# Fewer dummy products around the first transpose of a cross-attention and feed-forward kernel

**Trace summary.** How to read it: one execution, slowest core, us unless ns; L and a number is a source line. 1 busy time by engine, 2 the same in 40 slices (tenths; PEclk the granted TensorE clock), 3 DMA queues, 4 the chain that set the end, 5 groups by cost and what they waited for, 6 DMA issues and landing times.

```text
span 77.1 us, 1612 instructions; the slowest of 8 cores (76.1 to 77.1 us)
## 1 busy us (share of the span) xinstructions
PE 68.8 (89%) x464; PEld 56.0 (73%) x465; DVE 47.7 (62%) x128; ACT 34.0 (44%) x86; POOL 22.3 (29%) x40
## 2 busy tenths in 40 slices
PE   1999999969849599999999999999999999986960
PEld 0332863658748379989989899999897969965940
DVE  2431238764799969959589799598400175746850
ACT  1500292550593992956939839915111036014010
POOL 4360019029610100100101005502988800531000
PEclk9999999999999999999999999999999999999999
DMA  0899999992000000000000000000000000000000
GB/s 0 223 170 276 310 293 354 307 321 81 0 13 0 4 0 0 0 0 0 0 8 0 0 0 0 0 0 0 8 8 0 0 0 8 0 0 0 0 0 15
DMA packets 1804, 4.63 MB, mean 60 GB/s; under 512 B 220, under 2 KB 516, under 8 KB 1796
## 3 DMA queue, kind: packets, MB, share of 16 engines
q1 hardware_dynamic: 1652, 4.26, 18.9%
q10 hardware_dynamic: 144, 0.27, 1.5%
HBM read 4.50 MB, written 0.03 MB: 59 GB/s over the span
## 4 chain that ended last, share of the span: by engine, by line
PE 75%; DVE 12%; issue 8%; POOL 1%; DVEq 0%; ACT 0%; POOLq 0%; ACTq 0%
PE probsT L803 9%; PE probsT L883 9%; PE scores L768 7%; PE scores L770 6%; PE scores L769 6%; PE attn L768 5%; PE attn L770 5%; PE attn L769 5%; PE attn L879 4%; PE scores L782 4%; PE scores L871 3%; PE probsT L895 2%; DVE part_max L550 2%; PE attn L911 2%; DVE pT_lo L573 2%
## 5 line engine op out<-in xcount | busy, mean ns | idle before, releaser
L432 ACT CAST pT_hi<-probsT 128x512 fp32r<-128x512 f32 x21 | 11.8, 594 | 13.4 <-PE probsT L803 13.4
L550 DVE TENSOR_REDUCE part_max<-scores 128x1 f32<-128x512 f32 (+1 forms) x21 | 13.9, 678 | 5.7 <-PE scores L794 4.7
L441 ACT ACTIVATE probs<-scores,neg_max 128x512 f32<-128x512 f32 (+1 forms) x21 | 14.1, 691 | 2.3 <-DVE neg_max L555 2.3
L573 DVE TENSOR_TENSOR pT_lo<-probsT,pT_hi 128x512 fp32r<-128x512 f32 x21 | 13.7, 683 | 0.2
L803 PE MATMUL probsT<-ident,probs 128*128 128x128 f32 x84 | 11.3, 273 | 0.9 <-DVE pT_lo L573 0.9
L803 PEld LDWEIGHTS probsT<-ident,probs 128*128 128x128 f32 x84 | 9.8, 141 | 1.8 <-issue 1.1
L351 POOL TENSOR_SCALAR inv_rows<-ones,inv_sum 128x128 f32<-128x128 f32 x7 | 2.6, 371 | 25.1 <-DVE inv_sum L566 25.1
L768 PE MATMUL scores<-ctxT_hi,qk_hi 128*128 128x512 f32 (+1 forms) x18 | 8.0, 444 | 1.3 <-ACT probs L441 1.2
L883 PE MATMUL probsT<-dense 128*128 128x512 bf16 x20 | 7.6, 535 | 1.7 <-DVE dense L631 1.6
L879 PE MATMUL attn<-ones 128*128 128x128 f32 x64 | 7.9, 280 | 0.0
L768 PE MATMUL attn<-pT_hi,ctx_hi 128*128 128x256 f32 (+1 forms) x24 | 7.9, 330 | 0.0
(11 more groups left out here) (137 smaller groups left out, 114.8 us busy)
## 6 DMA issues: line engine op xcount, KB each, us to landing
ctx<-in_ctx SPq DMA_DIRECT2D x1, 768.0 KB, 9.5
ffn<-in_ffn SPq DMA_DIRECT2D x1, 768.0 KB, 12.1
wk<-in_wk SPq DMA_DIRECT2D x2, 256.0 KB, 5.2
ctxT<-in_ctxT SPq DMA_DIRECT2D x2, 256.0 KB, 5.5
wv<-in_wv SPq DMA_DIRECT2D x1, 512.0 KB
wo<-in_wo SPq DMA_DIRECT2D x1, 512.0 KB
wq<-in_wq ACTq DMA_DIRECT2D x1, 260.0 KB, 3.4
wq<-in_wq SPq DMA_DIRECT2D x1, 256.0 KB, 6.8
```

The source lines that it names most:

```text
L432: nc.scalar.copy(pT_hi[:, c, rows_of(t)], probsT[:, c, :]).then_inc(pT_hi_ready, 1)
L441: nc.scalar.activation(probs[:, t % PROBS, c0:c1], scores[:, k, 0:c1 - c0], ACT.Exp, bias=neg_max[:, t:t + 1], accum_out=part_sum[:, t, k: ...
L550: dve.tensor_reduce(part_max[:, t, k:k + 1], scores[:, k, 0:c1 - c0], AX.X, ALU.max).then_inc(maxima_found, 1)
L573: dve.tensor_tensor(pT_lo[:, c, rows_of(t)], probsT[:, c, :], pT_hi[:, c, rows_of(t)].bitcast(F32), ALU.subtract).then_inc(pT_lo_ready, 1)
```

**Timings so far.**

- time, median of 3 runs: 78.87 us (78.63 to 79.05)
- the profiled execution's own time: 78.65 us
- its span (slowest core, core 2): 77.1 us
- PE busy in the span: 68.8 us, 89%
- DVE, ACT, POOL busy: 62%, 44%, 29%
- granted clock of TensorE on the page: 9 of tenths in every slice
- share of PE in the chain that ended last: 75%

**Task.**

```python
x = x + xattn(layernorm(x), ctx_1024, Wq, Wkv, Wo, g_in, g_out, null_kv)
x = x + ffn(layernorm(x), w_gate, w_up, w_down)
# xattn: q = stable_layernorm(x, g_in) @ Wq ; k, v = split(context @ Wkv)
#        k, v = null key / value put ahead ; sim = (q * 64 ** -0.5) @ k.T
#        out = softmax(sim) @ v ; out = stable_layernorm(out @ Wo, g_out)
# ffn:   bitlinear(silu(bitlinear(x, w_gate)) * bitlinear(x, w_up), w_down)
```

**Patch.** The number of dummy products ahead of the transpose goes from twelve to nine, and that between the transpose and the queries from two to one. Nothing else differs.

```diff
-WARM, WARM_X, WARM_LAST, WARM_QUERIES, WARM_NORM, WARM_Y, WARM_HIDDEN = 12, 2, 4, 3, 18, 1, 13
+WARM, WARM_X, WARM_LAST, WARM_QUERIES, WARM_NORM, WARM_Y, WARM_HIDDEN = 9, 1, 4, 3, 18, 1, 13
```

**Effect.** Change in run time: +2.8%.

The kernel got slower: 81.19 us median (80.65 to 81.59) against 78.80 us (78.63 to 79.05), a ratio of 1.0277 with a 95% interval of 1.0212 to 1.0343. The profiled execution took 81.03 us.

The account below looks back on a forecast made before the run. TensorE was taken as the bound at the start, by its dummy products on some cores only. The slowest core, then core 3, takes 76.8 - 0.15 = 76.65 against 77.1 us: 0.45 gained, 78.87 to 78.4 us, range 77.9 to 79.5.

Parts of the forecast that it names:

- Nine products end at about 5.6 us, and early cores' transposes move ahead: Ahead of the transpose: core 2's moves from 6.82 to about 5.6 us, about 0.8 gained; cores 5, 6, 7 gain 0.4 to 0.7.
- the up to 0.4 us that the lower clock was to take back: On core 2, behind its earlier transpose: the next products run at the lower clock, giving back up to 0.4 us.
- The core whose input lands last gains nothing ahead of the transpose and sets the time: Ahead of the transpose on core 3: no gain, so it becomes the slowest core, at 76.65 us against 77.1.
- Taking a product from behind the transpose gives 0.15 us: Between transpose and queries: queries wait for xnT, written about 0.25 us before they started, less 0.1 of signalling: 0.15 gained.
- What follows the transpose keeps its duration: From the queries to the end: no change counted in the sum, core 3's 76.8 us less only 0.15.
- The way to end slower, at about 80.7 us: Idle TensorE holds one core at 1.2 GHz; queries and query-key products, 2.4 us, take up to twice that; slower: chance 0.21.

**Why the prediction was wrong.**

The main cause: with nine dummy products ahead of the transpose instead of twelve, TensorE stands idle for 1.16 to 1.35 us on five of eight cores until the normed input is written, and those cores then do their queries, query-key products or first scores at 1.2 GHz instead of 2.4. From the start of the transpose to the end they take 71.3 to 72.5 us where every core of the kernel before takes 70.2 to 70.3. With nine ahead and two behind, the whole loss was there (ratio 1.0263); with twelve ahead and one behind, the ratio was 0.9995 (0.9967 to 1.0024), though four of that kernel's ten executions took 80.0 to 81.5 us and are not in the ratio.

Step by step:

- *Nine products end at about 5.6 us, and early cores' transposes move ahead.* Right in the main. They end at 5.1 to 5.6, and three cores began the transpose at 5.90 to 5.93 us and finished at 76.1 to 76.2 us. The gain was forecast for a core that is free to start the transpose at 5.6 us, but all three waited 0.30 to 0.33 us for the input. Of the up to 0.4 us that the lower clock was to take back, 0.1 showed: their queries start 0.91 to 0.96 us after the transpose, against 0.87 at full clock.
- *The core whose input lands last gains nothing ahead of the transpose and sets the time.* Right in kind, wrong in size. The forecast took the latest input from a single execution, with a transpose at 6.58 us; the slowest core's started at 6.95, 0.13 us behind the slowest core's of before. The input landed later in this execution (VectorE's statistics of it start at 3.16 to 4.21 us, before at 2.79 to 3.84), and the latest transpose began at 7.18 us with two products behind it instead of one, at 7.03 with four. So even with 70.2 us behind it the slowest core would have taken 77.15 us, and the 0.45 us of gain would not have come.
- *Taking a product from behind the transpose gives 0.15 us.* It gives nothing. The queries start 0.87 us after the transpose with two products behind it (6.58 and 7.45 us on a core of the kernel before) and with one (6.72 and 7.59 with twelve ahead and one behind). The scaled copy of the input, which the queries read, is written 0.25 us before they start, and the sum took 0.1 of that for signalling and the rest for waiting behind the second product. But where TensorE visibly waits for the copy, the whole 0.25 us passes (written at 7.29, queries at 7.54 on a core of the changed kernel), so none of it was that product's. The term was 0.15 us and measured 0.
- *What follows the transpose keeps its duration.* This is the step that failed. The sum takes a late core's 76.8 us of before, less 0.15, so it puts what the idle time does to the clock at nothing. It was taken from cores of the kernel before, of which none was idle for more than 0.26 us ahead of the transpose; the sum carried it over to cores that would be idle for over 1 us, and gave 78.4 us. The term it left out measured 2.3 us on the slowest core, and it is nearly all of the loss of 2.4 us.
- *The way to end slower, at about 80.7 us: a core held at 1.2 GHz through its queries and query-key products.* This is what happened, at 81.2 us. Queries of 1.93 us against 1.07 and query-key products at about 1.7 times their length are that mechanism. It was given a chance of 0.21 as the accident of one core; two of the eight cores were held so and three more lost the clock in the other form below, all five that waited over 1 us; with eight cores and the slowest one counting, one is enough. It also reached further than priced: the first score products ran at half speed too (1.94 us against 1.10 for two).
- *One form was not thought of.* On three cores the clock had risen, as their transposes of 0.24 us show, and fell afterwards, to a granted 0.50 from 9.4 us until 12.8 us on one of them. That cost 1.1 to 1.4 us, where a clock that had not risen cost 2.3.

Rival explanations: a late input alone is not it, since a core of the kernel with twelve ahead and one behind, whose transpose began at 6.72 us after 0.23 us of idle time, ended at 76.9 us, where a core of the changed kernel with its transpose at 6.75 after 1.16 us ended at 78.3. The number of dummy products is not it either: with all of them in place, and the input's transfer issued behind another so that TensorE was idle for 1.39 to 2.90 us, every core took 71.3 to 72.9 us from the transpose to the end. More dummy work behind the idle time did not repair the kernel: with nine ahead and four behind it took 81.6 us, although four of its five cores that were idle for 0.99 us or more kept 70.2 to 70.3 us from the transpose to the end. The second half of the change may have a smaller part. With twelve products ahead (in one kernel the last three of them released by the mean of the input) and one behind, 7 of 14 executions had a core or two with a fallen clock, and took 80.0 to 81.5 us; the kernel before, with two behind, had one such in 25. No trace shows how the second product guards the clock, so this stays open.

The Trainium skill says in "TensorE: Matmul & The Clock Gate", section "What's actually happening", that "the default state is throttled, and activity releases the throttle". By that rule the dummy products are what buys the clock, and the trace agrees: nine dummy products took 4.00 us on six cores of the changed kernel, 0.44 us each, and 3.48 us on the one whose clock rose earliest, at 4.4 us. The same section says that the window over which activity is judged is free-running and isn't reset by the kernel's start, so that the point of change moves. Here it moved from core to core: on the kernel before, where all cores started their twelve products at 1.6 us, these took from 4.17 to 5.28 us.

**What to carry to other kernels.**

Dummy products ahead of a wait cost their time on cores where they outlast it, and on the other cores they cost nothing and keep the clock up: before removing some, look at the cores on which the awaited data comes last, and count the idle time that would be left there, not the time saved on the others. When all cores must finish, price the clock for the worst core, and take that core's wait from more than one execution, with both forms of loss (not risen, and fallen again). The span less the start of the first dependent instruction, core by core, separates a later start from slower work in one number.

**What the runs showed of the hardware.**

- A clock that had not risen at the start is not in the granted-clock column: core 0 of the changed kernel reads 1.00 for 8 to 13 us while its queries, query-key products and first scores take 1.7 to 1.8 times their length. A fall after the rise is: 0.50.
- Idle times up to 0.45 us cost nothing on any core traced here. From 0.58 us on the same idle time ended both ways. Of nine cores that were idle for 0.58 to 0.99 us, in three kernels, two had transposes of 0.32 us, so that their clock had not risen, and both took 73.0 to 73.1 us from there to the end. On the other seven the transpose took 0.24 us, and six of them took 70.1 to 70.3 us and one 71.3.
- More work behind an idle time can keep a clock that is up. Two cores of different kernels, each with nine products in 4.00 us, 1.04 us of idle time and the transpose at 6.65 us, took 71.6 us from there with two products behind it and 70.3 with four.
- A fallen clock stayed at 1.2 GHz although TensorE was busy throughout: TensorE was busy for 1.00 of the time from 9 to 12 us on core 7 of the changed kernel, with a granted clock of 0.50 from 10 to 12 us.
